# Residuals of the last two images built on a base that GpSimd prepares, and the closing additions dealt out anew

## What was changed

GpSimd computes `x * rstd + z_bias` of images 30 and 31 into slots of `u`, sorted by parity, after its additions to image 26 (`base`). The residual of these images is then `sum * half_scale + base`, on contiguous columns: one instruction for image 30, two halves for image 31. ScalarE's relu has no scale and bias there, and writes the rows in their order into another slot. `u` has six slots. The additions at the end are dealt out anew: image 27 goes by the accumulating DMA; GpSimd adds the first half of 28, the whole of 29 and the first half of 30; VectorE adds the second halves of 28 and 30 and the whole of 31. GpSimd's additions to the last four images no longer wait for `diffs_ready`. The stores go out in another order, and ScalarE's queue issues the one of the first half of image 30.

```diff
--- before.py
+++ after.py
@@ -48,10 +48,13 @@
     PLAIN = 0
     SEEDS = (B - 7, B - 3)
     WARM = 4
-    TAIL = 5
+    TAIL = 4
     LATE = B - 2
     SLOTS = (BATCH, 2)
     DIFFS = (2, BATCH)
+    RING = 6
+    BASED = (B - 2, B - 1)
+    BRANCH_SLOT = {B - 2: (B - 6) % RING, B - 1: (B - 2) % RING}
     Y_MAX = float(TAPS * C)
     assert C == P and HALF == 512 and B % BATCH == 0
 
@@ -72,7 +75,7 @@
 
         planes = [sb(f"planes{l}", [P, SLOTS[l], EROWS + HR, WP], BF16) for l in range(L)]
         diffs = [sb(f"diffs{l}", [P, DIFFS[l], 2, HR, WP], BF16) for l in range(L)]
-        u = sb("u", [P, BATCH, PIX], F32)
+        u = sb("u", [P, RING, PIX], F32)
         warm = sb("warm", [P, HALF], BF16)
         ones = sb("ones", [P, 1], BF16)
         probe = sb("probe", [P, 1], BF16)
@@ -134,13 +137,14 @@
         shared_done = [sem(f"shared_done{l}") for l in range(L)]
         seeded = [sem(f"seeded{l}") for l in range(L)]
         conv_done = [sem(f"conv_done{l}") for l in range(L)]
+        base_ready = sem("base_ready")
         u_ready = sem("u_ready")
         v_ready = sem("v_ready")
         out_ready = sem("out_ready")
         tail_u = sem("tail_u")
         tail_v = sem("tail_v")
         tail_out = sem("tail_out")
-        x_added = [sem(f"x_added{j}") for j in range(BATCH)]
+        x_added = [sem(f"x_added{j}") for j in range(RING)]
         stored = sem("stored")
 
         CLEARS = 3
@@ -179,14 +183,23 @@
 
             return i % 2 == 1 and i < B - TAIL
 
-        def added(i):
-
-            return sum(0 if by_dma(n) else ADDS // HALVES if n >= B - TAIL else ADDS for n in range(i + 1))
+        def on_vector(i, h):
+
+            return i == B - 1 or (i in (B - 4, B - 2) and h == 1)
+
+        def added(i, h=HALVES - 1):
+
+            whole = sum(0 if by_dma(n) or on_vector(n, k) else ADDS // HALVES for n in range(i) for k in range(HALVES))
+            return whole + (0 if by_dma(i) else sum(0 if on_vector(i, k) else ADDS // HALVES for k in range(h + 1)))
+
+        def finished(i, h):
+
+            return sum(on_vector(n, k) for n in range(B - TAIL, i + 1) for k in range(HALVES) if (n, k) <= (i, h))
 
         def wait_added(eng, i):
 
             if by_dma(i):
-                eng.wait_ge(x_added[i % BATCH], 16 * (i // BATCH + 1))
+                eng.wait_ge(x_added[i % RING], 16 * (i // RING + 1))
             else:
                 eng.wait_ge(out_ready, added(i))
 
@@ -199,6 +212,14 @@
             full = tile.rearrange("p r c -> p (r c)")
             return bass.AP(full.tensor, full.offset + 1,
                            [list(full.ap[0]), [EROWS * WP, 2], [WP, HR], [1, W]])
+
+        def sorted_rows(i):
+
+            return u[:, i % RING, :].rearrange("p (e s) -> p e s", e=2)
+
+        def branch(i):
+
+            return u[:, BRANCH_SLOT.get(i, i % RING), :]
 
         def half(h, n=HALVES):
             return slice(h * (PIX // n), (h + 1) * (PIX // n))
@@ -230,21 +251,27 @@
             for i in range(BATCH, B):
                 sp.wait_ge(x_loaded[i % BATCH], 16 * (i // BATCH))
                 sp.dma_start(xs[:, i, :], x_dram[i]).then_inc(x_loaded[i % BATCH], 16)
-            for i in range(B - TAIL):
+            def store(i):
                 wait_added(sp, i)
                 sp.dma_start(out_dram[i], xs[:, i, :]).then_inc(stored, 16)
 
             def store_half(i, h):
-                n = i - (B - TAIL)
-                if h == 0 and i < B - 1:
-                    sp.wait_ge(out_ready, added(i))
+                if on_vector(i, h):
+                    sp.wait_ge(tail_out, finished(i, h))
                 else:
-                    sp.wait_ge(tail_out, n + (h if i == B - 1 else 0) + 1)
+                    sp.wait_ge(out_ready, added(i, h))
                 sp.dma_start(out_dram[i][:, half(h)], xs[:, i, half(h)]).then_inc(stored, 16)
 
-            for i in range(B - TAIL, B):
-                for h in (1, 0) if i == B - 2 else (0, 1):
-                    store_half(i, h)
+            for i in range(B - TAIL - 1):
+                store(i)
+            store_half(B - 4, 1)
+            store_half(B - 4, 0)
+            store(B - 5)
+            store_half(B - 3, 0)
+            store_half(B - 3, 1)
+            store_half(B - 2, 1)
+            store_half(B - 1, 0)
+            store_half(B - 1, 1)
             sp.wait_ge(stored, 16 * (B - TAIL + TAIL * HALVES))
 
         @block.scalar
@@ -311,15 +338,24 @@
 
                 if not has(i):
                     return
+                if i in BASED:
+                    z = sorted_rows(i).rearrange("p e (r c) -> p e r c", c=W)
+                    if i == B - 1:
+                        act.wait_ge(v_ready, B - 1)
+                        for h in range(HALVES):
+                            rows = slice(h * HR // HALVES, (h + 1) * HR // HALVES)
+                            act.wait_ge(tail_u, h + 2)
+                            nc.scalar.activation(by_parity(branch(i))[:, :, rows], z[:, :, rows], ACT.Relu).then_inc(tail_v, 1)
+                        act.wait_ge(out_ready, added(B - 2, 0))
+                        act.dma_start(out_dram[B - 2][:, half(0)], xs[:, B - 2, half(0)]).then_inc(stored, 16)
+                    else:
+                        act.wait_ge(tail_u, 1)
+                        act.wait_ge(out_ready, added(B - 6))
+                        nc.scalar.activation(by_parity(branch(i)), z, ACT.Relu).then_inc(v_ready, 1)
+                    return
                 act.wait_ge(bias_ready, i // BATCH + 1)
-                if i == B - 1:
-                    for h in range(HALVES):
-                        act.wait_ge(tail_u, h + 1)
-                        nc.scalar.activation(u[:, i % BATCH, half(h)], u[:, i % BATCH, half(h)], ACT.Relu, bias=z_bias[:, i:i + 1],
-                                             scale=rstd[:, i:i + 1]).then_inc(tail_v, 1)
-                    return
                 act.wait_ge(u_ready, i + 1)
-                nc.scalar.activation(u[:, i % BATCH, :], u[:, i % BATCH, :], ACT.Relu, bias=z_bias[:, i:i + 1],
+                nc.scalar.activation(u[:, i % RING, :], u[:, i % RING, :], ACT.Relu, bias=z_bias[:, i:i + 1],
                                      scale=rstd[:, i:i + 1]).then_inc(v_ready, 1)
 
             for t in range(-1, END):
@@ -405,25 +441,20 @@
                 sums = bank(1, i)
                 dve.wait_ge(conv_done[1], i + 1)
                 dve.wait_ge(scal_step, scals(i // BATCH) + SCAL)
-                if i >= BATCH:
-
-                    wait_added(dve, i - BATCH)
-                    if i - BATCH >= B - TAIL:
-                        dve.wait_ge(tail_out, i - BATCH - (B - TAIL) + 1)
-                if i == B - 1:
-                    for h in range(HALVES):
-                        rows = slice(h * (HR // HALVES), (h + 1) * (HR // HALVES))
-                        for e in range(2):
-                            ins = nc.vector.scalar_tensor_tensor(
-                                out=by_parity(u[:, i % BATCH, :])[:, e, rows], in0=sums[:, e, :].rearrange("p (r c) -> p r c", c=W)[:, rows],
-                                scalar=y_scale[:, i:i + 1], in1=by_parity(image(i))[:, e, rows], op0=ALU.mult, op1=ALU.add)
-                        ins.then_inc(tail_u, 1)
-                        if h == 0:
-                            finish(i - 1)
-                    return
+                if i in BASED:
+                    dve.wait_ge(base_ready, i - BASED[0] + 1)
+                    z = sorted_rows(i)
+                    parts = HALVES if i == B - 1 else 1
+                    for h in range(parts):
+                        cols = slice(h * HALF // parts, (h + 1) * HALF // parts)
+                        nc.vector.scalar_tensor_tensor(out=z[:, :, cols], in0=sums[:, :, cols], scalar=half_scale[:], in1=z[:, :, cols],
+                                                       op0=ALU.mult, op1=ALU.add).then_inc(tail_u, 1)
+                    return
+                if i >= RING:
+                    wait_added(dve, i - RING)
                 for e in range(2):
                     ins = nc.vector.scalar_tensor_tensor(
-                        out=by_parity(u[:, i % BATCH, :])[:, e], in0=sums[:, e, :].rearrange("p (r c) -> p r c", c=W),
+                        out=by_parity(u[:, i % RING, :])[:, e], in0=sums[:, e, :].rearrange("p (r c) -> p r c", c=W),
                         scalar=y_scale[:, i:i + 1], in1=by_parity(image(i))[:, e], op0=ALU.mult, op1=ALU.add)
                 ins.then_inc(u_ready, 1)
 
@@ -440,12 +471,14 @@
 
             def finish(i):
 
-                for h in range(0 if i == B - 1 else 1, HALVES):
+                for h in range(HALVES):
+                    if not on_vector(i, h):
+                        continue
                     if i == B - 1:
                         dve.wait_ge(tail_v, h + 1)
                     else:
                         dve.wait_ge(v_ready, i + 1)
```

(30 more changed lines are left out.)

## The computation

```python
def _L0_conv_ref(x, w1, gamma1, beta1, mean1, var1, w2, gamma2, beta2, mean2, var2):
    out = _pad(x)                                   # one row below, one column on either side
    out = _conv(bsign(out), bsign(w1))              # kernels of 2 x 3, bsign(x) = sign(x)
    out = jax.nn.relu(_bn(out, gamma1, beta1, mean1, var1))
    out = _pad(out)
    out = _conv(bsign(out), bsign(w2))
    out = _bn(out, gamma2, beta2, mean2, var2) + x
    return jax.nn.relu(out)
...
x = x + _L0_conv_ref(_gn(x), ...)                   # x: (32, 128, 32, 32), float32; 32 groups
```

## Where the time went without the edit

| | |
|---|---|
| Time, median of 3 runs | 157.26 us (156.92 to 157.33) |
| Profiled execution | 157.02 us, span 155.1 us |
| TensorE busy | 141.0 us (91% of the span) |
| VectorE busy | 142.6 us (92%) |
| ScalarE busy | 133.5 us (86%) |
| GpSimd busy | 97.8 us (63%) |
| HBM read and written | 17.57 MB and 16.78 MB, 221 GB/s over the span |
| The chain that ended last, by engine | TensorE 56%, VectorE 22%, issue 7%, GpSimd 5%, DMA 3%, ScalarE 3% |

### One profiled run, no edit

One profiled execution on the slowest core, in us unless ns is written; L12 is line 12 of the kernel. 1 busy time (PEld: TensorE's weight loads), 2 busy tenths in 40 slices (PEclk: granted clock), 3 DMA queues, 4 the chain that ended last, 5 costly groups with the idle time before them and its releaser, 6 DMA issues.

```text
span 155.1 us, 2341 instructions
## 1 busy us (share of the span) xinstructions
PE 141.0 (91%) x625; PEld 60.0 (39%) x625; DVE 142.6 (92%) x288; ACT 133.5 (86%) x152; POOL 97.8 (63%) x193
## 2 busy tenths in 40 slices
PE   6678999998999979999999999999999999999900
PEld 2224444343344424444444444444444444444300
DVE  2999999999999789999999999999999899997992
ACT  3259757999979997999999999999999999997860
POOL 1775523484689409892689448952988288917890
PEclk9999999999999999999999999999999999999995
DMA  5999999999998999949637936767465945692977
GB/s 150 330 414 419 401 405 404 409 399 344 314 393 250 288 314 380 351 111 314 186 143 132 331 75 270 135 270 137 192 165 168 277 153 169 151 310 51 363 287 296
DMA packets 12396, 41.31 MB, mean 266 GB/s; under 512 B 1504, under 2 KB 1504, under 8 KB 12384
## 3 DMA queue, kind: packets, MB, share of 16 engines
q1 hardware_dynamic: 10368, 34.35, 57.0%
q0 software_dynamic: 1872, 6.82, 23.0%
q10 hardware_dynamic: 144, 0.00, 0.1%
HBM read 17.57 MB, written 16.78 MB: 221 GB/s over the span
## 4 chain that ended last, share of the span: by engine, by line
PE 56%; DVE 22%; issue 7%; POOL 5%; DMA 3%; ACT 3%; DVEq 1%; SPq 1%; POOLq 0%; ACTq 0%
PE acc L752 31%; PE acc L734 16%; PE acc L713 9%; DVE bn L354 7%; DVE u L425 6%; DMA xs<-x 3%; DVE diffs L399 3%; DVE xs L448 2%; POOL xs L660 2%; ACT planes L295 1%; DVE stat L363 1%; DVE u L417 1%; ACT u L322 1%; ACT planes L280 1%; POOL rstd L625 1%
## 5 line engine op out<-in xcount | busy, mean ns | idle before, releaser
L752 PE MATMUL acc<-diffs,w_sign 128*128 128x512 bf16 x324 | 80.0, 383 | 0.8 <-DVE diffs L399 0.6
L660 POOL TENSOR_TENSOR xs<-xs,u 128x256 f32<-128x256 f32 x64 | 47.4, 773 | 22.1 <-DVE diffs L399 22.1
L752 PEld LDWEIGHTS acc<-diffs,w_sign 128*128 128x128 bf16 x324 | 30.8, 97 | 42.7 <-DVE diffs L399 4.0
L734 PE MATMUL acc<-planes,w_sum 128*128 128x512 bf16 x162 | 44.5, 383 | 1.2 <-DVE u L425 1.2
L399 DVE TENSOR_TENSOR diffs<-planes 128x1088 bf16<-128x1088 bf16 x54 | 42.9, 794 | 2.4 <-ACT planes L295 1.7
L354 DVE BATCH_NORM_STATS2 bn<-xs 128x6 f32<-128x512 f32 x64 | 42.8, 678 | 1.9 <-DMA xs<-x 1.9
L425 DVE SCALAR_TENSOR_TENSOR u<-acc,y_scale,xs 128x512 f32<-128x512 f32 x62 | 43.2, 737 | 1.4 <-POOL gtmp L621 1.1
L280 ACT ACTIVATE planes<-xs,neg_mean 128x1024 bf16<-128x1024 f32 x32 | 36.9, 1153 | 6.2 <-POOL neg_mean L583 6.0
L322 ACT ACTIVATE u<-u,z_bias,rstd 128x1024 f32<-128x1024 f32 x31 | 38.5, 1241 | 0.9 <-DVE u L425 0.9
L295 ACT ACTIVATE planes<-acc,th_bias 128x1024 bf16<-128x1024 f32 x32 | 35.5, 1110 | 2.0 <-PE acc L713 1.5
L308 ACT COPY acc<-acc 128x512 f32<-128x512 f32 x50 | 29.4, 589 | 6.6 <-PE acc L734 6.5
(11 more groups left out here) (61 smaller groups left out, 44.3 us busy)
## 6 DMA issues: line engine op xcount, KB each, us to landing
xs<-x SPq DMA_DIRECT2D x31, 512.0 KB, 5.7
out<-xs SPq DMA_DIRECT2D x27, 512.0 KB, 3.4
xs<-u POOLq DMA_DIRECT2D x13, 512.0 KB, 6.0
out<-xs SPq DMA_DIRECT2D x10, 256.0 KB, 2.3
w_raw<-w SPq DMA_DIRECT2D x2, 384.0 KB, 6.5
xs<-x SPq DMA_DIRECT2D x2, 256.0 KB, 3.0
prm_sb<-prm ACTq DMA_DIRECT2D x1, 4.0 KB, 3.0
```

The costliest lines, as they stand in the source:

```text
L660: nc.gpsimd.tensor_tensor(xi, xi, u[:, i % BATCH, half(h, ADDS)], ALU.add).then_inc(out_ready, 1)
L734: ins = nc.tensor.matmul(sums[:, 0, :], w_sum[:, l, k, :], planes[l][:, i % SLOTS[l], EROWS:EROWS + HR, k:k + W], start=(k == 0), stop=(k ...
L752: ins = nc.tensor.matmul(sums[:, e, :], w_sign[:, l, e * KW + k, :], diffs[l][:, q, e, :, k:k + W], start=False, stop=(k == KW - 1), skip_ ...
```

## A guess before measuring

In-order stores behind image 27's transfer, landing at 151.6 us, were to bound the end: issues and landing gave at least 156.0, remaining bytes 157.0, against 155.1, so 0.9 to 1.9 us more. Forecast 158.4 us, range 156.3 to 160.3.

## On the chip

The kernel now needs 2.1% more time.

The changed kernel takes 160.06 us (median of 5 runs, 159.91 to 161.27) against 157.26 us before: a ratio of 1.0206, 95% interval 1.0174 to 1.0238. It is slower by about 2%. One of the five runs of the kernel before fell in a slower state (159.36 us); ratios are worked out from the fast runs alone and are not the quotients of the medians.

The account below looks back on a forecast made before the run.

Parts of the forecast that it names:

- the sign: Whole kernel: slower, by 0.9 to 1.9 us at the end; chances slower 0.59, same 0.12, faster 0.29.
- VectorE loses two additions of 0.7 to 1 us, so that its last ends at about 151.0 instead of 152.2: VectorE's closing additions: two fewer, residuals of much the same length, last addition at about 151.0 us instead of 152.2.
- The gain of 1.2 us: VectorE's tail: the gain would reach the end only if products took 1.1 us and image 27 landed near 149.
- Each product of GpSimd takes 1.5 us: GpSimd after image 26's additions: two new 128x1024 products, 1.5 us each (1.1 to 2.8), from 142.6 to 145.6 us.
- The transfer of image 27 takes 6.0 us to land: Accumulating transfer issued only after the products, at 145.6 us; median landing of 6.0 us puts it at 151.6.
- SyncE's order holds later images back, and the bytes left then set the end: SyncE's stores: images 29, 30 (half), 31 wait until 151.6 us; 2.1 MB then need 5.4 us, ending at 157.0.
- Six slots of u save nothing, since TensorE had no gaps: Before the tail: TensorE sets the pace until about 144 us, so six slots of u gain nothing.

## Looking back

### Why the prediction had the direction right and the size wrong

The forecast was 158.4 us, 1.1 us slower; measured was 160.06, 2.8 us slower.

**The main cause** of the slowdown lies in the last 15 us. From the residual of image 29 to the end the kernel took 11.2 us before and 15.2 after. What set the end of the changed kernel is one addition of VectorE, to the second half of image 28, which took 5.34 us instead of 0.68 to 1.2: it got no turn until a run of six GpSimd additions was over, which followed the issue of an accumulating transfer without a break. Since SyncE stores in order and that half comes first, the first store of the last five images left at 149.4 us instead of 145.5, with 2.62 MB behind it. With a break of 0.86 us behind the issue, and all the work kept, the addition took 0.68 us, and the same stretch 13.5 us; the median fell from 160.06 to 159.03 us and the ratio to the kernel before from 1.0206 to 1.0109. So ending the hold won 1.7 us of the 4.0, net of what the break itself cost.

The other 2.3 us stay when the addition is no longer held, and there GpSimd's additions set the end. In the kernel with the break they begin 2.8 us after the residual of image 29 instead of 0.2, behind the two new products, the issue of image 27's transfer and the break, and the last ends at 153.7 us, 9.7 us after that residual instead of 7.2. The second half of image 29 is stored as soon as it is added (152.4), and images 30 and 31 stand behind it. This is read from one trace: no run takes the products or the issue away alone. With image 27 added by GpSimd instead of the transfer, VectorE's addition took 1.07 us, yet the time was 160.61: GpSimd's additions then ended at 154.9 and set the end.

That the sign came out right is in part luck. The forecast was added up from image 27's transfer, which was to land at 151.6 us and hold the stores back until then; it landed at 148.3 and held nothing back.

Step by step:

- *VectorE loses two additions of 0.7 to 1 us, so that its last ends at about 151.0 instead of 152.2.* This step failed, and the error in size comes from it: the last one ended at 154.7. I took the durations of the kernel before for additions that would meet GpSimd in a new order, and one of them took 5.34 us. The gain of 1.2 us was not added up either (two such additions are 1.4 to 2.0 us), and the last addition before began at 151.5, not at 150.6.
- *Each product of GpSimd takes 1.5 us.* The first took 1.18 us; the second showed 1.65 beside VectorE's difference of planes. The pair took 2.83 us against the 3.0 assumed.
- *The transfer of image 27 takes 6.0 us to land.* It took 4.53 us. The median was that of all transfers of the kernel before (4.6 to 9.4 us); while this one moved its bytes, nothing else was on the queues.
- *SyncE's order holds later images back, and the bytes left then set the end.* The order and the bytes did set the end, but what held the queue was the half of image 28 that VectorE was late with: image 27 had landed at 148.3, 1.1 us before the first store left. So five images were left instead of four.
- *Six slots of u save nothing, since TensorE had no gaps.* Wrong: they take 1.2 us off at image 7, where the residual waited for image 3's transfer to land at 54.56 us. I read "no gaps" off shares of whole slices; from 40 to 60 us TensorE was busy for 18.9 us before and for 20.0 after. With the slots alone the kernel before took 156.46 us against 156.99.

Where VectorE's addition met a single GpSimd addition it took 0.87 to 1.21 us, against 0.68 alone. The Trainium skill, SBUF — State Buffer, section "Who interferes with whom", states that an operation of VectorE with two inputs in SBUF contends with a GpSimd instruction that reads SBUF, that the port pair they share is an exclusive lock, and that the order of issue decides which of them blocks. This case agrees for these single meetings. In the run behind the issue VectorE waited for all six instructions and not for one, 5.34 us; there the measurement decides.

### What to carry to other kernels

Before work moves onto GpSimd, look in the plan for the place where an issue of a transfer is followed at once by a run of its instructions, and for VectorE instructions with two SBUF inputs that meet this run; a break of 0.86 us behind the issue was cheap here against a hold of 4.7 us, but it delays GpSimd's own work, which then was the next limit. Issuing the transfer behind the additions was not tried. Where stores leave in order near the end, take the time at which the first of them can leave, and the bytes behind it, ahead of any engine's sum. And a slot that an accumulating transfer frees is held until the transfer lands: 9.4 us here while loads and stores ran, 4.5 us near the end.

### What the runs showed of the hardware that was not expected

A run of GpSimd additions that follows the issue of an accumulating transfer without a break kept VectorE's addition out until the run's end: 5.34 us, 3.82 us when VectorE began later, 5.34 us with more waits that were already satisfied. With 0.85 us of idle time between the issue and the run, or without the issue, VectorE waited for one instruction only (1.13 and 1.07 us). Shorter pauses may do: in the changed kernel an issue at 128.20 us is followed by four small operations, 0.08 us apart, and then by four additions that show 0.72 to 1.21 us, and VectorE's difference of planes, also with two inputs in SBUF, waited for one of these (1.17 us against 0.71). Which of the two, the pauses or the small operations, does this is not shown. In the run that holds, each addition shows 0.96 to 1.02 us though the next begins 0.68 us after it; after a break they show 0.72. What in the chip does this the runs do not tell. The residuals beside GpSimd's additions in the kernel before, with one input in PSUM, kept their 0.73 to 0.75 us for 512 elements.
